# First attention of a decoder: scores computed twice from stacks of 96 rows instead of transposing the probabilities

## The chip, the cores and the metric

The kernel runs on all 8 cores of one Trainium2 chip. There is no communication between cores: core c takes batch c // 4 and, from the second half on, the 128 rows numbered c % 4 of that batch. The metric is the device time of the slowest core in microseconds (us). The engines are TensorE (PE), VectorE (DVE), ScalarE (ACT), GpSimd (POOL) and SyncE (SP), which issues the loads.

## What is computed

Two decoder layers with a layer norm behind each step. The change touches the first step alone, the causal attention with 32 heads of 32 columns and a prefix of 10 adapter rows:

```python
qkv = jnp.einsum('btc,oc->bto', x, w_attn)              # x: 512 x 1024, w_attn: 3072 x 1024
q, k, v = heads(qkv)                                    # 32 heads of 32
q, k = _apply_rope(q, cos, sin), _apply_rope(k, cos, sin)
scores = jnp.einsum('bhqd,bhkd->bhqk', q, k) / jnp.sqrt(hd)
scores = jnp.where(causal, scores, -jnp.inf)
attn = jax.nn.softmax(scores, axis=-1)
y = jnp.einsum('bhqk,bhkd->bhqd', attn, v)
ascores = jnp.einsum('bhqd,xhkd->bhqk', q, ak) / jnp.sqrt(C)    # ak, av: the prefix through w_attn
y = y + jnp.einsum('bhqk,xhkd->bhqd', gating[0] * softmax(ascores), av)
out = jnp.einsum('btc,oc->bto', y, w_proj)
x = _layernorm(x + out)                                 # then cross attention, a linear layer with LoRA, layer 1
```

## The kernel before

Every float32 operand of a large product is split in two float16 parts, high and low, and the product is taken three times (high x high, high x low, low x high). `three` does that for small products.

`stage_attention0` works on all 512 rows of its batch on each core. Heads are taken in 8 groups of 4 (`NG`, `G`). A **round** (`ROUND`) is 16 **slots**. In a slot of round r TensorE does a quarter of one 128-row tile's projection for group r (`project`, 6 matmuls of 384 columns), and beside it the attention of one **unit** u: one head of one 128-row tile of queries. Four units, the four heads of a tile, are a **window**; tiles are taken in the order 3, 0, 2, 1, so a window's keys are 512, 128, 384 and 256 long (`key_len`). Unit 0 is in slot 20 (`START`). Each engine runs through one written-out loop over slots; the order within a slot is the order of the code, and semaphores tie the engines together. There is no other scheduler.

The steps of unit u in the kernel before, each at its lag in slots:

- lag 0, two units at a time on even slots: `scores` on PE, three products for two heads side by side in row groups of 32, into one of two banks `SC`; on DVE `biased_scores`, one custom instruction that adds the mask `bias`, writes `probs` to SBUF and gives the negated row maximum `nmax`.
- lag 1: ACT takes the exponential of `probs` in place, with the sum of each row into `tot`.
- lag 3: PE `turn_probs` transposes the float32 probabilities, one transpose for each 128 keys; ACT copies the result to `pT_h` (float16).
- lag 4 (`LOW`): DVE makes `pT_l`, the PSUM bank minus `pT_h`.
- lag 5 (`ATTEND`): PE `attend`, three matmuls of 32 columns for each 128 keys.

For each window there follow `prefix_attend`, `normalise` on DVE (division by the sums; the float32 addition at L537 has both inputs in SBUF), `turn_y` and the split of its result. Each tile's q and k go from PSUM to SBUF on ACT (`evac`), are rotated on POOL (`rope`, four instructions), and two tiles at a time are transposed by PE (`turn_qk`, 4 float32 transposes) and split by ACT (`qk_hi`) and DVE (`qk_lo`). POOL also makes the low part of the weights of the rounds 2 to 7 (`weights`, L645 and L647, two instructions for each of four parts of a round). The names `p_st`, `xo`, `xoT` and `s` are staging and destination of the output projection's weights, which are split on the side (`piece`). The stages behind (`stage_dense`, `stage_layer1`) are not touched.

## Time and profile before

| | us |
|---|---|
| median of 3 runs | 641.5 |
| lowest and highest of the 3 | 637.91 and 695.14 |
| the profiled execution, device time | 636.98 |
| span of its slowest core (0) | 635.2 |
| spans of its 8 cores | 626.0 to 635.2 |
| first attention in it | about 0 to 326 |

The span runs from the first to the last instruction of the core; the device time of the same execution is 1.8 us longer. Times below are counted from the start of the span of core 0. A round of 16 slots takes 34.9 us, a slot 2.18 us on average.

### The profile page before, as it was taken

The page shows a single profiled execution, that of the slowest core. Times are in us where ns is not written, and L with a number is a line of the kernel's source. Part 1 is how long each engine was busy: PE and PEld are TensorE (multiplying, and loading weights), DVE is VectorE, ACT ScalarE, POOL GpSimd, SP SyncE. Part 2 cuts the span into 40 slices and gives each one's busy share as a digit, 9 for nine tenths or more (in the row PEclk, how much of TensorE's full clock was granted, in tenths as well). Part 3 has the DMA queues.
Part 4 walks back from the last instruction along what each step waited for, and adds up shares of the span by engine and source line. Part 5 has one row for each costly group of instructions (what it writes and reads, how often), then busy time and mean ns, then how long its engine had stood idle before and what let it go on. Part 6 is the DMA issues. An engine that isn't in the chain of part 4 may idle for free. (4 is left out here: it accounts for less than half of the span.)

```text
span 635.2 us, 13511 instructions; the slowest of 8 cores (626.0 to 635.2 us)
## 1 busy us (share of the span) xinstructions
PE 545.7 (86%) x5061; PEld 346.6 (55%) x5068; DVE 449.4 (71%) x1079; ACT 338.6 (53%) x794; POOL 270.7 (43%) x316
## 2 busy tenths in 40 slices
PE   4769999999999999997979589999997997888542
PEld 1335565666666656665544335555695675884220
DVE  3556878777868778768654888878646986785554
ACT  4446666676767676657526232222235994666030
POOL 0364647665646646131006872212235880216220
PEclk9897999999999999999979889999998999789965
DMA  8842313131231600000007235000058951659400
GB/s 221 264 151 85 118 51 90 54 108 60 74 95 28 212 39 3 2 1 3 2 2 271 67 116 232 1 2 2 0 212 313 263 210 34 233 199 178 88 1 33
DMA packets 17073, 65.33 MB, mean 103 GB/s; under 512 B 4080, under 2 KB 5488, under 8 KB 15472
## 3 DMA queue, kind: packets, MB, share of 16 engines
q1 hardware_dynamic: 16464, 61.06, 29.4%
q0 software_dynamic: 544, 3.41, 3.0%
q8 instruction: 41, 0.67, 0.4%
q14 instruction: 24, 0.20, 0.1%
HBM read 66.29 MB, written 0.52 MB: 105 GB/s over the span
## 5 line engine op out<-in xcount | busy, mean ns | idle before, releaser
L279 PE MATMUL bank<-a_w_h,xT 128*128 128x384 f16 x512 | 150.0, 338 | 14.3 <-DVE a_w_l L70 9.5
L482 ACT ACTIVATE a_probsT_h<-bank 128x512 f16<-128x512 f32 (+3 forms) x128 | 55.6, 435 | 62.5 <-PE bank L330 61.9
L279 PE MATMUL bank<-a_w_l,xT 128*128 128x384 f16 x256 | 86.7, 339 | 0.0
L279 PEld LDWEIGHTS bank<-a_w_h,xT 128*128 128x128 f16 x512 | 52.6, 103 | 47.7 <-DVE a_w_l L70 11.6
L476 ACT ACTIVATE a_probs<-a_probs,a_nmax 128x512 f32<-128x512 f32 (+3 forms) x128 | 71.8, 561 | 9.2 <-DVE a_nmax L521 9.0
L521 DVE CUSTOM_DVE_ANT_0 a_probs<-bank,a_bias 128x512 f32<-128x512 f32 (+3 forms) x128 | 57.3, 483 | 22.6 <-PE bank L320 21.2
L656 POOL TENSOR_TENSOR a_t<-a_qk,a_cos 128x256 f32<-128x256 f32 x32 | 24.3, 758 | 106.5 <-ACT a_qk L444 86.9
L70 DVE SCALAR_TENSOR_TENSOR a_probsT_l<-bank,a_probsT_h 128x512 f16<-128x512 f32 (+3 forms) x128 | 61.4, 480 | 7.4 <-ACT a_probsT_h L482 6.5
L330 PE MATMUL bank<-ident,a_probs 128*128 128x128 f32 x320 | 60.1, 286 | 1.2 <-DVE a_probsT_l L70 1.2
L330 PEld LDWEIGHTS bank<-ident,a_probs 128*128 128x128 f32 x320 | 36.3, 141 | 19.5 <-ACT a_probs L476 8.6
L254 PE MATMUL bank<-a_v_h,a_probsT_h 128*128 128x32 f16 x320 | 37.6, 178 | 5.5 <-DVE yT_l L70 5.4
L647 POOL TENSOR_TENSOR a_w_l<-a_w_st,a_w_h 128x768 f16<-128x768 f32 x24 | 40.1, 1671 | 2.0
L841 PE MATMUL bank<-de_w_h,xT 128*128 128x512 f16 x128 | 39.4, 379 | 0.0
L255 PE MATMUL bank<-a_v_l,a_probsT_h 128*128 128x32 f16 x320 | 37.0, 177 | 0.0
L256 PE MATMUL bank<-a_v_h,a_probsT_l 128*128 128x32 f16 x320 | 37.0, 177 | 0.0
L841 PE MATMUL bank<-s,yT_h 128*128 128x512 f16 x100 | 32.4, 408 | 5.2 <-DVE de_sums L1083 3.4
L254 PEld LDWEIGHTS bank<-a_v_h,a_probsT_h 128*128 128x128 f16 x320 | 29.5, 100 | 8.9 <-DVE yT_l L70 8.5
L737 POOL TENSOR_TENSOR de_rstd<-de_ve,de_half 128x1 f32<-128x1 f32 x12 | 6.6, 550 | 64.8 <-DVE de_ve L718 64.8
L279 PEld LDWEIGHTS bank<-a_w_l,xT 128*128 128x128 f16 x256 | 25.5, 100 | 10.3 <-issue 1.5
L660 POOL TENSOR_TENSOR a_t<-a_qk,a_sin 128x128 f32<-128x128 f32 x64 | 30.8, 501 | 0.0
L438 ACT ACTIVATE a_w_h<-a_w_st 128x768 f16<-128x768 f32 x32 | 26.6, 835 | 5.7 <-DMA a_w_st<-in_w_attn 5.7
L255 PEld LDWEIGHTS bank<-a_v_l,a_probsT_h 128*128 128x128 f16 x320 | 27.1, 97 | 1.3
(314 smaller groups left out, 1511.9 us busy)
## 6 DMA issues: line engine op xcount, KB each, us to landing
a_w_st<-in_w_attn SPq DMA_DIRECT2D x32, 384.0 KB, 3.5
de_p_st<-in_w_base SPq DMA_DIRECT2D x8, 512.0 KB, 4.4
s<-in_w_q SPq DMA_DIRECT2D x1, 4096.0 KB, 13.9
l_s<-in_w_xq SPq DMA_DIRECT2D x4, 1024.0 KB, 10.3
l_s<-in_w_o SPq DMA_DIRECT2D x1, 4096.0 KB, 17.2
s<-in_w_xk SPq DMA_DIRECT2D x1, 4096.0 KB, 26.4
l_s<-in_ctxT SPq DMA_DIRECT2D x1, 4096.0 KB, 15.9
l_s<-in_ctx_rows SPq DMA_DIRECT2D x1, 3072.0 KB, 11.5
```

The costliest lines, as they stand in the source:

```text
L70: return eng.scalar_tensor_tensor(out=out, in0=src, scalar=scale, in1=hi, op0=ALU.mult, op1=ALU.subtract)
L254: pe.matmul(out, lh, rh, start=start, stop=False)
L255: pe.matmul(out, lh, rl, start=False, stop=False)
L256: return pe.matmul(out, ll, rh, start=False, stop=stop)
L279: mm = pe.matmul(LIN[i % 2][:, 0:QKV], m.xT[:, i, k, int(p == 2), :], (w_l if p == 1 else w_h)[:, lg % 2, k, :], start=(n == 0), stop=(n = ...
L330: mm = pe.transpose(PT[u % 2][:, c * P:(c + 1) * P], probs[:, u % RING, c * P:(c + 1) * P], m.ident[:, :])
L476: act.activation(probs[:, u % RING, 0:n], probs[:, u % RING, 0:n], ACT.Exp, bias=nmax[:, u % RING:u % RING + 1], scale=-1.0, accum_out=tot ...
L482: act.activation(pT_h[:, u % 4, 0:n], PT[u % 2][:, 0:n], ACT.Copy).then_inc(pt_hi, 1)
L521: dve.tensor_tensor_reduce(probs[:, u % RING, 0:n], SC[u % 2][:, 0:n], bias[:, T - n:T], -1.0, BIG, ALU.add, ALU.min, nmax[:, u % RING:u % ...
L647: pool.tensor_tensor(w_l[:, lg % 2, at, :], w_st[:, at, :], w_h[:, lg % 2, at, :], ALU.subtract).then_inc(w_lo, 1)
L660: pool.tensor_tensor(o2[:, :, :, z * h:(z + 1) * h], src[:, :, :, (1 - z) * h:(2 - z) * h], sn, ALU.mult).then_inc(rope_part, 1)
L841: mm = pe.matmul(bank(n, h)[:, :], lhs(k, int(z == 2)), (rhs_l if z == 1 else rhs_h)[:, k, halves(h)], start=(i == 0), stop=(last and i == ...
```

## The change

TensorE no longer transposes the probabilities. Instead the scores are computed a second time with the keys on partitions.

- `rope_hi` (ACT) and `rope_lo` (DVE) write the high and low parts of the rotated q and k side by side in `r_p`, q as high, high, low and k as high, low, high. `stack` transposes them in float16, 16 transposes of 96 rows at a time. `stack_queries` (ACT) and `stack_keys` (DVE) copy them to `stacks`, which lies in the memory of `m.x`. One matmul over 96 rows gives all three products.
- `scores` is one matmul for each unit, into the only bank `SC`, in every slot. `biased_scores` gives the maximum (its other output, `masked`, is read by nobody).
- Once a window, `turn_max` (PE, float32) turns the four maxima into rows, and `max_rows` (ACT) writes them under the queries' stack; the keys' stack has selecting rows there, which POOL writes at the start.
- `keyed_scores` (lag 5, PE): for each 128 keys one matmul over 100 rows, and one more for the mask of the diagonal. ACT takes the exponential of the bank twice, as `pT_h` (float16) and as `exps` (float32); DVE at lag 6 subtracts one from the other. `attend` is at lag 7, on 33 columns, the last of which gives the sums.
- The prefix part: a stack of its own (`stack_prefix`), its division on DVE ahead of its transposes (`prefix_weights`), so `normalise` has one instruction less, and its last addition reads PSUM.
- `x` can be loaded into `m.x` only when the stacks have been read.

The core of the diff:

```diff
-        EXP, TURN, LOW, ATTEND = 1, 3, 4, 5
+        KEYED, LOW, ATTEND = 5, 6, 7
-        LIN, SC, PT, OB = m.ps[0:2], m.ps[2:4], m.ps[4:6], m.ps[6:8]
+        LIN, SC, QT, PT, OB = m.ps[0:2], m.ps[2], m.ps[3], m.ps[4:6], m.ps[6:8]
...
+                    if t % 2 == 0:
+                        sp.wait_ge(st_ready, ROUND * (NG - 1 + t // 2))
                     sp.dma_start(m.x[:, t, :], d["x"][t * P:(t + 1) * P, :]).then_inc(x_in, 16)
...
-                def turn_qk(lg, n):
+                def stack(lg, n):
+                    pe.wait_ge(r_lo, 2 * (TT * lg + 2 * n + 2))
+                    for z, bank in enumerate((QT, LIN[1])):
...
+                        for j in range(G):
+                            for t in range(2):
+                                src = packed(2 * n + t)[:, FIRST[z] + j * P:FIRST[z] + j * P + STACK]
+                                mm = pe.transpose(out[0:STACK, (2 * j + t) * P:(2 * j + t + 1) * P], src, ident_h[:, :])
...
                     wait(pe, biased, u)
-                    for p in range(3):
-                        for j in (u % G, u % G + 1):
...
-                def turn_probs(u):
...
+                    pe.matmul(SC[:, 0:n], stacks[0:STACK, g % 2, 0, u % G, rows_of(w)], stacks[0:STACK, g % 2, 1, u % G, 0:n],
+                              start=True, stop=True).then_inc(s_ready, 1)
+                def turn_max(w):
+                    pe.wait_ge(biased, G * (w + 1))
...
+                    pe.matmul(QT[0:FULL, 0:P], nmax[:, w % 2, :], m.ident[:, :], start=True, stop=True).then_inc(mx_ready, 1)
+                def keyed_scores(u):
...
+                    for c in range(n // P):
+                        at = slice(c * P, (c + 1) * P)
+                        own = c == n // P - 1
+                        if own:
+                            pe.matmul(PT[u % 2][:, at], mask_b[:, :], ident_b[:, :], start=True, stop=False)
+                        mm = pe.matmul(PT[u % 2][:, at], stacks[0:FULL, g % 2, 1, u % G, at], stacks[0:FULL, g % 2, 0, u % G, rows_of(w)],
+                                       start=not own, stop=True)
...
+                def rope_hi(lg, t):
...
+                    act.activation(r_p[:, t, :, 0:2 * HD].rearrange("p s (c n) -> p s c n", c=2),
...
+                        act.activation(pT_h[:, u % 4, 0:n], PT[u % 2][:, 0:n], ACT.Exp).then_inc(exp_hi, 1)
+                        wait(act, pt_lo, u - RING + 1)
+                        act.activation(exps[:, u % RING, 0:n], PT[u % 2][:, 0:n], ACT.Exp).then_inc(exp_done, 1)
...
+                def rope_lo(lg, t):
+                    dve.wait_ge(r_hi, TT * lg + t + 1)
+                    heads = r[:, t % 2, :].rearrange("p (s n) -> p s n", n=HD)
+                    dve.tensor_tensor(r_p[:, t, 0:G, 2 * HD:3 * HD], heads[:, 0:G, :], r_p[:, t, 0:G, 0:HD], ALU.subtract).then_inc(r_lo, 1)
+                    dve.tensor_tensor(r_p[:, t, G - 1:2 * G - 1, 3 * HD:P], heads[:, G:2 * G, :], r_p[:, t, G:2 * G, 0:HD], ALU.subtract)\
+                        .then_inc(r_lo, 1)
+                def stack_keys(lg, n):
+                    dve.wait_ge(stacked, 4 * lg + 2 * n + 2)
...
+                def prefix_weights(g):
+                    dve.wait_ge(as_exp, g + 1)
...
-                        split_lo(dve, pT_l[:, u % 4, 0:n], PT[u % 2][:, 0:n], 1.0, pT_h[:, u % 4, 0:n]).then_inc(pt_lo, 1)
+                        dve.tensor_tensor(pT_l[:, u % 4, 0:n], exps[:, u % RING, 0:n], pT_h[:, u % 4, 0:n], ALU.subtract)\
+                            .then_inc(pt_lo, 1)
...
+                for y in range(2):
+                    pool.tensor_scalar(stacks[STACK:FULL, y, 1, :, :], m.ident[STACK:FULL, STACK:FULL].unsqueeze(2).broadcast_to([G, G, T]),
+                                       WS, 0.0, ALU.mult, ALU.add).then_inc(selected, 1)
```

On VectorE, slots 4 to 6 of a round: the window with 512 keys begins, and the softmax of the prefix is in slot 5. Before:

```order
L521 ISA a_probs,a_nmax<-bank,a_bias 128x512
L521 ISA a_nmax 128x1
L70 SCALAR_TENSOR_TENSOR a_v_l<-bank,a_v_h 128x128
L70 SCALAR_TENSOR_TENSOR yT_l<-bank,yT_h 128x128
L70 SCALAR_TENSOR_TENSOR a_probsT_l<-bank,a_probsT_h 128x256
L532 RECIPROCAL a_rc<-a_tot 128x8
L534 TENSOR_TENSOR a_y<-bank,a_rc 128x128
L535 TENSOR_TENSOR a_ya<-bank,a_rc 128x128
L537 TENSOR_TENSOR a_y<-a_y,a_ya 128x128
L542 TENSOR_REDUCE a_anm<-bank 128x16
L544 TENSOR_TENSOR a_ab<-bank,a_anm 128x160
```

And now, from the end of slot 5's softmax on:

```order
L70 SCALAR_TENSOR_TENSOR a_avz_l<-bank,a_gate,a_avz_h 40x128
L637 TENSOR_REDUCE a_asum<-a_aprobs 128x16
L639 RECIPROCAL a_arc<-a_asum 128x16
L641 TENSOR_TENSOR a_aprobs<-a_aprobs,a_arc 128x160
L622 TENSOR_TENSOR a_r_p<-a_r,a_r_p 128x4x32
L623 TENSOR_TENSOR a_r_p<-a_r,a_r_p 128x4x32
L713 TENSOR_TENSOR a_probsT_l<-a_exps,a_probsT_h 128x256
L602 ISA a_masked,a_nmax<-bank,a_bias 128x512
L602 ISA a_nmax 128x1
L70 SCALAR_TENSOR_TENSOR yT_l<-bank,yT_h 128x128
```

The prefix's division (L637 to L641) and two subtractions of the rope (L622, L623) now stand ahead of slot 6's `LOW` and maximum; the maximum (L602) stands once in each slot, where L521 stood twice on every second; and the subtraction for the probabilities has two inputs in SBUF (`a_exps`, `a_probsT_h`), where it had `bank`.

On TensorE, slot 4 of a round, the start of the window with 512 keys, up to the attention's matmuls. Before:

```order
L320 MATMUL bank<-a_qkT_h 128x512 x2
L320 MATMUL bank<-a_qkT_l,a_qkT_h 128x512 x2
L320 MATMUL bank<-a_qkT_h,a_qkT_l 128x512 x2
L330 MATMUL bank<-ident,a_probs 128x128 x2
L254 MATMUL bank<-a_v_h,a_probsT_h 128x32
```

Now (`x` is the memory of the stacks):

```order
L350 MATMUL bank<-x 128x512
L358 MATMUL bank<-ident,a_nmax 100x128
L373 MATMUL bank<-x 128x128 x2
L372 MATMUL bank<-a_ident_b,a_mask_b 128x128
L373 MATMUL bank<-x 128x128
L279 MATMUL bank<-a_v_h,a_probsT_h 128x33
```

Six score matmuls for two units and the transposes have become one score matmul for one unit, the maxima's matmul, and the second scores (384 keys here) with the mask.

## Rows read from the trace of the kernel before

**Rows 1.** The page's first part: span, and busy time of two engines.
```profile
span 635.2 us, 13511 instructions; the slowest of 8 cores (626.0 to 635.2 us)
...
PE 545.7 (86%) x5061; PEld 346.6 (55%) x5068; DVE 449.4 (71%) x1079; ACT 338.6 (53%) x794; POOL 270.7 (43%) x316
```
**Rows 2.** Stretches: us; busy PE, PEld, DVE, ACT, POOL (count); PEclk, DMA, GB/s.
```profile
216.70:251.60 34.90, 33.80 (x379) 21.91 (x378) 27.29 (x85) 24.55 (x72) 20.84 (x28) 1.00 0.21 75
251.60:285.90 34.30, 33.73 (x378) 21.82 (x376) 23.82 (x83) 19.92 (x66) 10.13 (x20) 1.00 0.01 2
285.90:326.00 40.10, 34.53 (x387) 22.26 (x389) 28.88 (x104) 24.11 (x77) 2.28 (x4) 0.98 0.01 2
```
**Rows 3.** Timeline of PE in one round: start us, us, engine, line, operation.
```profile
150.95 0.33 PE L279 MATMUL bank<-a_w_h,xT 128*128 128x384 f16 x1
151.11 0.33 PE L279 MATMUL bank<-a_w_l,xT 128*128 128x384 f16 x1
...
151.93 0.60 PE L306 MATMUL bank<-ident,a_r 128*128 128x128 f32 x4
152.36 0.38 PE L330 MATMUL bank<-ident,a_probs 128*128 128x128 f32 x2
...
153.94 0.39 PE L320 MATMUL bank<-a_qkT_h 32*128 32x512 f16 x2
...
154.69 0.44 PE L330 MATMUL bank<-ident,a_probs 128*128 128x128 f32 x2
```
**Rows 4.** DVE's groups in four rounds, 112 to 251.6: busy us, mean ns, idle before.
```profile
L70 DVE SCALAR_TENSOR_TENSOR a_probsT_l<-bank,a_probsT_h 128x384 f16<-128x384 f32 (+3 forms) x64 | 30.7, 479 | 1.7 <-ACT a_probsT_h L482 1.4
...
L70 DVE SCALAR_TENSOR_TENSOR s<-xo,s 128x1024 f16<-128x1024 f32 x4 | 10.2, 2555 | 0.0
L537 DVE TENSOR_TENSOR a_y<-a_y,a_ya 128x128 f32<-128x128 f32 x16 | 10.1, 632 | 0.6
L70 DVE SCALAR_TENSOR_TENSOR a_qkT_l<-bank,a_qkT_h 128x512 f16<-128x512 f32 x8 | 5.5, 683 | 6.6 <-ACT a_qkT_h L449 6.6
...
L70 DVE SCALAR_TENSOR_TENSOR s<-xoT,s 128x1024 f16<-128x1024 f32 x4 | 4.9, 1220 | 0.0
...
...
L535 DVE TENSOR_TENSOR a_ya<-bank,a_rc 128x128 f32<-128x128 f32 x16 | 4.5, 280 | 0.0
```
**Rows 5.** L537 alone, in 90:250 and in 285:330: min/median/max ns, first and last start.
```profile
L537 DVE TENSOR_TENSOR a_y<-a_y,a_ya x18: 382/642/770, 97.2 to 245.2; 128x128 f32<-128x128 f32 x18
...
L537 DVE TENSOR_TENSOR a_y<-a_y,a_ya x7: 291/292/764, 288.1 to 324.9; 128x128 f32<-128x128 f32 x7
```
**Rows 6.** Timeline of DVE from 203.9: start us, us, engine, line, operation.
```profile
204.10 2.55 DVE L70 SCALAR_TENSOR_TENSOR s<-xo,s 128x1024 f16<-128x1024 f32 x1
```
**Rows 7.** Timeline of POOL in the same stretch.
```profile
203.93 1.64 POOL L647 TENSOR_TENSOR a_w_l<-a_w_st,a_w_h 128x768 f16<-128x768 f32 x1
205.54 1.80 POOL L645 TENSOR_SCALAR a_w_st<-a_w_st 128x768 f32<-128x768 f32 x1
```
**Rows 8.** POOL's two groups of the weights in the same four rounds, as rows 4.
```profile
L647 POOL TENSOR_TENSOR a_w_l<-a_w_st,a_w_h 128x768 f16<-128x768 f32 x16 | 26.3, 1645 | 1.3
L645 POOL TENSOR_SCALAR a_w_st<-a_w_st 128x768 f32<-128x768 f32 x16 | 17.5, 1096 | 1.8 <-ACT a_w_h L438 1.8
```
**Rows 9.** ACT's groups of the units in the same four rounds.
```profile
L476 ACT ACTIVATE a_probs<-a_probs,a_nmax 128x256 f32<-128x256 f32 (+3 forms) x64 | 35.9, 561 | 2.3 <-DVE a_nmax L521 2.3
L482 ACT ACTIVATE a_probsT_h<-bank 128x384 f16<-128x384 f32 (+3 forms) x65 | 28.3, 435 | 29.7 <-PE bank L330 29.3
...
L476 ACT ACTIVATION_READ_ACCUMULATOR a_probs<-a_probs,a_nmax 128x1 f32 x64 | 12.7, 199 | 0.0
...
L449 ACT ACTIVATE a_qkT_h<-bank 128x512 f16<-128x512 f32 x8 | 4.8, 597 | 10.3 <-PE bank L306 10.3
```
**Rows 10.** Timeline of PE at the start of the second round: the wait before.
```profile
45.42 1.11 PE L306 MATMUL bank<-ident,a_r 128*128 128x128 f32 x4 [4.59 <-POOL a_r L664]
```
**Rows 11.** A load of 512 KB: issues, KB each, us to landing (the page's last part).
```profile
de_p_st<-in_w_base SPq DMA_DIRECT2D x8, 512.0 KB, 4.4
```

More of the change, by code:

```diff
@@ L197, in attending, with stacked_by, turned_by @@
             return g if s % ROUND == at and 0 <= g < NG else None
+        def stacked_by(s):
+            return sum(ROUND * lg + at < s for lg in range(NG) for at in QK_AT)
+        def turned_by(s):
+            return sum(START + G * (w + 1) < s for w in range(WINS))
         def finished(s):
@@ L340, in attend, with stack_prefix @@
                         at = slice(c * P, (c + 1) * P)
-                        mm = three(OB[w % 2][:, j * HD:(j + 1) * HD], pT_h[:, u % 4, at], pT_l[:, u % 4, at],
-                                   v_h[:, g % 3, c, j * HD:(j + 1) * HD], v_l[:, g % 3, c, j * HD:(j + 1) * HD],
-                                   c == 0, c == last - 1)
+                        mm = three(OB[w % 2][:, j * HV:(j + 1) * HV], pT_h[:, u % 4, at], pT_l[:, u % 4, at],
+                                   v_h[:, g % 3, c, j, 0:HV], v_l[:, g % 3, c, j, 0:HV], c == 0, c == last - 1)
                     mm.then_inc(av_done, 1)
+                def stack_prefix(g):
+                    pe.wait_ge(ak_done, g + 1)
+                    pe.wait_ge(k_stacked, 2 * (g + 1))
+                    for j in range(G):
+                        out = LIN[1][0:STACK, j * NPRE:(j + 1) * NPRE]
+                        pe.matmul(out, pick[:, j, 2 * HD:5 * HD], ak_p[:, g % 2, 0, :], start=True, stop=False)
+                        mm = pe.matmul(out, pick[:, j, 0:STACK], ak_p[:, g % 2, 1, :], start=False, stop=True)
+                    mm.then_inc(aks_ready, 1)
                 def prefix_scores(g):
@@ L419, in _ @@
                         if s == QK_AT[0]:
-                            pe.wait_ge(const_in, 16 * 7)
-                        turn_qk(*part)
+                            pe.wait_ge(prepared, 8)
+                        stack(*part)
+                    if (g := attending(s + 1, PS_AT)) is not None:
+                        stack_prefix(g)
                     if s in COLS_AT:
@@ L490, in _ @@
                         act.wait_ge(at_ready, g + 1)
-                        wait(act, ap_done, TT * g)
-                        act.activation(apT_h[:, :, :], LIN[0][0:GP, :].rearrange("p (w n) -> p w n", w=TT), ACT.Copy)\
+                        wait(act, ap_done, TT * (g - 1))
+                        act.activation(apT_h[:, g % 2, :, :], LIN[0][0:GP, :].rearrange("p (w n) -> p w n", w=TT), ACT.Copy)\
                             .then_inc(at_hi, 1)
-                    if j == 3 and (w := window(s, 2)) is not None:
+                    if j == 1 and (w := window(s, 3)) is not None:
                         act.wait_ge(yt_ready, w + 1)
-                        rows = slice(tile_of(w) * P, (tile_of(w) + 1) * P)
-                        act.activation(m.yT_h[:, w // TT, rows], OB[w % 2][:, YT], ACT.Copy).then_inc(yt_hi, 1)
+                        act.activation(m.yT_h[:, w // TT, rows_of(w)], OB[w % 2][:, YT], ACT.Copy).then_inc(yt_hi, 1)
+                    for part in finished(s - 2):
+                        rope_hi(*part)
+                    for part in qk_part(s):
+                        stack_queries(*part)
                     if at in w_at(s) and s // ROUND + 1 < NG:
@@ L529, in normalise @@
+                    out = y[:, i, :].rearrange("p (g n) -> p g n", g=G)
+                    sums = OB[i][:, Y].rearrange("p (g n) -> p g n", g=G)
                     dve.wait_ge(av_done, G * (w + 1))
-                    dve.wait_ge(ap_done, w + 1)
-                    wait(dve, yt_ready, w - 1)
-                    dve.reciprocal(rc[:, i, :, :], tot[:, w % (2 * TT), :, :]).then_inc(o_step, 1)
-                    dve.wait_ge(o_step, base + 1)
-                    dve.tensor_tensor(four(y[:, i, :]), four(OB[i][:, Y]), over(0), ALU.mult).then_inc(o_step, 1)
@@ L535, in normalise @@
-                    dve.tensor_tensor(four(ya[:, :]), four(OB[i][:, YP]), over(1), ALU.mult).then_inc(o_step, 1)
-                    dve.wait_ge(o_step, base + 3)
-                    dve.tensor_tensor(y[:, i, :], y[:, i, :], ya[:, :], ALU.add).then_inc(y_done, 1)
+                    wait(dve, yt_ready, w - 1)
+                    dve.reciprocal(rc[:, i, :], sums[:, :, HD]).then_inc(o_step, 1)
+                    dve.wait_ge(o_step, base + 1)
+                    dve.tensor_tensor(out, sums[:, :, 0:HD], rc[:, i, :].unsqueeze(2).broadcast_to([P, G, HD]), ALU.mult)\
+                        .then_inc(o_step, 1)
@@ L669, in prefix_parts @@
-                    masked = lambda out, part: pool.tensor_tensor(out, akv[:, part, :].unsqueeze(1).broadcast_to([P, G, NPRE]),
-                                                                  bm[:, :].unsqueeze(2).broadcast_to([P, G, NPRE]), ALU.mult)
                     pool.wait_ge(z_sum, lg + 1)
+                    wait(pool, ak_done, lg)
+                    pool.tensor_scalar(ak[:, :], akv[:, 0, :], 1 / WS, 0.0, ALU.mult, ALU.add).then_inc(ak_step, 1)
+                    wait(pool, aks_ready, lg - 1)
```

256 lines of the change are left out of this document (149 added, 107 removed).

## Prediction

> **What bounds the kernel now.** First the page's busy shares: TensorE is busy 86% of the span, VectorE 71% [rows 1]. That is an average, so I next cut the first attention into its rounds with the view of stretches [rows 2]. Rounds 3 to 6, 112 to 251.6, are alike, and the last stands in the rows: 34.9 us, TensorE busy 33.8 of them at the full granted clock, VectorE 27.3, ScalarE 24.5, GpSimd 20.8. TensorE bounds the stage, but VectorE has only 7.6 us a round free. In round 7 (251.6 to 285.9) GpSimd has no more weights to split and falls to 10.1 us; from 285.9 on the projections are over, and 32 slots take 40.1 us with every engine partly idle.
>
> How much TensorE really works is read from starts, not from busy time, since its matmuls overlap [rows 3]: a 384-column float16 matmul starts every 0.16 us (0.42 ns a column), a float32 transpose every 0.11 us (four from 151.93 to 152.36), and the six score matmuls of two 512-key units take 0.75 us up to the next start, 153.94 to 154.69.
>
> **The change on TensorE.** Removed in a round: 40 transposes of probabilities, 4.4 us; scores, 8 pairs with a mean of 320 keys, (0.09 + 0.66 x 320/512) = 0.50 each, 4.0 us; 8 transposes of q and k, 0.9 us. Together 9.3. Added: scores once, 16 x 320 columns x 0.42 ns = 2.2; the same columns again with keys on partitions, 2.2; 16 masks of 128 columns at 0.055, 0.9; 32 stack transposes at 0.055, 1.8; four `turn_max`, float32 of 128 columns, not seen here as a plain matmul: at least the transpose's 0.11 and at most a 512-column pair's 0.25 each, I take 0.16, 0.7; the small matmuls of the prefix 0.3. Together 8.1. So TensorE wins 1.2 us a round, 10 us in all, if nothing makes it wait. The change moves matmuls much more than it saves them.
>
> **The change on ScalarE.** Per unit the exponential from SBUF (561 ns), its read of the sum (199) and the copy (435) become two exponentials from PSUM, about 435 each [rows 9]: 0.33 us less, 5.2 a round; the copies for q and k go, 1.2. Added are `rope_hi` (4 x 0.6 for 512 elements, as L449), `stack_queries` (2 x 1.05 for 1024, by the slope of the same rows) and `max_rows` (4 x 0.6): 6.9. ScalarE stays near 25 of 34.9 us and does not bound.
>
> **The change on VectorE, its work.** In a round [rows 4]: `qk_lo` goes (1.4), L535 goes (1.1), the last addition costs 1.2 where L537 took 2.5, and the sum of the prefix moves without cost. Added: `rope_lo`, 8 subtractions of 128 elements, 0.29 each as L537's minimum [rows 5], 2.3; `stack_keys`, 2 copies of 1024 from PSUM, between 0.68 (as L70 on 512, if 16-bit data go at double rate) and 1.2, I take 1.2, 2.4; the prefix's division and copy, about 1.0. The maximum costs the same, and `pT_l` in itself too. Net +2.0: 29.3 us a round. Still under 34.9.
>
> **The change on VectorE, the wait.** `pT_l` now reads two inputs from SBUF, and so does `rope_lo`. The trace has such instructions. L537 takes 292 ns where GpSimd is idle and a median of 642 where it works [rows 5]; its mean in the four rounds is 632 [rows 4]. The clearest case: the split of a weights' piece with 1024 elements takes 1.22 us for four of the eight and 2.55 for the other four [rows 4]. One of the long ones starts at 204.10 [rows 6], while GpSimd's L647 runs until 205.57, and ends at 206.65, 1.1 after it; the next GpSimd instruction, L645, starts at 205.54 and takes 1.80 [rows 7] where its mean is 1.10 [rows 8]. So each waits for the other's whole instruction. The Trainium skill says just that ("SBUF — State Buffer", Who interferes with whom): a VectorE instruction with two SBUF inputs and a GpSimd instruction that reads SBUF exclude each other, and the second to issue blocks until the first is done. By that rule, the trace agrees.
>
> What it costs: 25 such instructions more in a round (16 + 8 + 1). The mean wait of one that comes at any time is the sum of squares of GpSimd's durations over twice the time. In four rounds L647 gives 16 x 1.65² = 43, L645 16 x 1.10² = 19, and the remaining 40 us of GpSimd (20.84 x 4 less 44, [rows 2, 8]), the rope's, taken at 0.6 each, 40 x 0.6 = 24: 86/(2 x 139.6) = 0.31 us. L537's own excess is 0.34. 25 x 0.31 = 7.7 us. Its bounds are 0 (GpSimd always idle just then) and 25 x 0.48, L537's longest excess, 12. VectorE then wants 37 us a round, more than the 34.9 in which TensorE gets through, and takes over as the bound.
>
> **New waits around it.** There is one bank `SC` and one unit in a slot: TensorE's scores of slot s+1 wait for VectorE's maximum of slot s, and VectorE's loop cannot run ahead. Three places force VectorE to idle as well. In slot 5 `prefix_weights` waits for the exponential that ScalarE does in slot 6, behind that slot's two exponentials: about 1.2 us, behind which stand slot 6's `LOW`, its maximum, and so slot 7 on TensorE. In slots 2 and 10 `stack_keys` waits in the same slot for TensorE's slot to end, where `qk_lo` came one slot later: up to 0.8 each. I take 2 us of forced idle. Sum: 29.3 + 7.7 + 2 = 39 us a round. TensorE's saving is inside this and worth nothing. Slots 20 to 111 are 5.75 rounds with full GpSimd load: 5.75 x (39 - 34.9) = +23.6 us.
>
> **The other rounds.** Round 7: VectorE 23.8 + 2 + about 2.5 of wait + 2 of idle is 30 of 34.3, so TensorE bounds it, -1 to +2, I take 0. The end (slots 128 on): no rope, no GpSimd; the lags are 2 slots longer at 1.25 us a slot at most, and four loads of 512 KB of `x`, 4.4 us each [rows 11] and overlapping, start only after the last second scores, beside some 4 us of remaining steps: +2, between -2 and +5. The start: GpSimd first writes two blocks of 2048 elements, 2.9 us each by L645's 1.10 us for 768, ahead of the first rope, which is mostly hidden by the wait for the second tile; but the chain projection, rope, `rope_hi`, `rope_lo`, `stack` is longer than rope, `turn_qk` by 0.6 + 0.6 and by 0.9 of 16 transposes, and TensorE stands at its end: it waited 4.59 us before 45.42 [rows 10]. It comes twice. +5, between +2 and +8.
>
> **Sum.** Against the profiled execution, 636.98 us: 637 + 23.6 + 0 + 2 + 5 = 667.6, so **668 us**. The median of the three runs is 4.5 us above that execution, the lowest 0.9; I keep the sum against the execution. The measurement cannot tell 2% (13 us) from no change.
>
> **The rivals.**
>
> (a) *The wait falls into idle time.* VectorE has 7.6 us a round free, and a wait in them is free. Then rounds stay at 33.7 to 34.9, only start and end cost: 637 + 7 - 0 to 8 = 636 to 645. For it: L537's waits cost nothing that one sees now. Against: idle time lies in front of particular instructions, and each slot's maximum stands behind a `LOW`.
>
> (b) *Faster.* TensorE's own starts (96 projections at 0.16, 15.4; the 9.3 above; and some 200 small matmuls of the attention and the prefix, which I take at 7; an estimate of 32) leave some 3 us a round in which it waits; longer lags (5 and 7 for 3 and 5) could take those away together with the 1.2: 4.3 x 6.75 rounds = 29, so 637 + 7 - 29 = 615, and anything to 628. It decides where VectorE's demand stays under 31 us a round, which needs the excess per instruction under 0.1 us. The rows say three times that [rows 4, 5]. That ScalarE gets no heavier speaks for it.
>
> (c) *Much slower, by the ping-pong.* The forced waits do not fill up but add: in slots 5 to 7 about 2 us and in slots 10 to 12 about 2.5 (a `stack_keys` after the wait, a weights' piece of 1.22 and more, then `LOW` and the maximum, all before TensorE's slot 12). With those a round takes 41.5: 5.75 x 6.6 + 7 = +45, 682; with the long end of start and end 690.
>
> (d) By the instruction order the transposes are really gone and the second scores there, so the change does what it says.
>
> A rule of the Trainium skill would make VectorE's own work smaller ("VectorE: DVE Perf Modes", Why PSUM operands drop a tier: 16-bit data from PSUM may still go two elements a cycle). By it `stack_keys` costs 0.65 instead of 1.2, and the sum would be 6 us lower, 662; no row here has a 16-bit source in PSUM.
>
> **How the numbers follow.** Forecast, VectorE-bound rounds (650 to 680): 0.50. (a): 0.24. (b): 0.14. (c), over 680: 0.12. The range leaves out (b) and the far end of (c): 630 to 690. Slower by over 2% is the forecast and (c), 0.62; within, (a), 0.24; faster, (b), 0.14.
>
> **What would show it.** Right: the stretches of rounds 2 to 5 show VectorE busy over 95% and 38 to 40 us long, TensorE's idle time before the scores ended by the maximum (L602), the group of `pT_l` (L713) with a mean near 0.8 us where L70 had 0.48, and round 7 close to 34. Wrong: L713 near 0.49, or rounds of 34 with TensorE waiting for nobody; then (a) or (b). If rounds exceed 40 with VectorE idle, (c). The forecast fails altogether if VectorE's waits lie where it had nothing else to do.

## The result, and the profile after

The changed kernel takes 698.05 us (median of 4 runs, 691.51 to 716.61) where the kernel before takes 641.38 (4 runs on the same chip, 637.91 to 695.14). Some executions of either kernel fall into a slower state of the chip, and every ratio here compares the others alone: 1.083, 95% interval 1.075 to 1.091. The kernel is slower by 53 us in that comparison and by 57 in the medians, where 31 us were forecast; 668 us and the range up to 690 were too low.

Where the time went is best read by stage. The marks are the starts of ScalarE's copy of q and k of a round's last tile (L444 before, L502 after) and the last `turn_y`. From the timelines, median of the eight cores, us ("round" is the mean of rounds 3 to 6; the runs e1 to e12 are those of the next section):

```
                        start  rounds 1-6  (round)  round 7   end   attention
before                   41.1     208.0    (34.9)     34.3    39.3    323.4
after                    46.5     241.8    (40.7)     35.0    52.0    375.2
e1  prefix back          47.3     231.1    (38.5)     34.1    50.7    364.1
e2  stacks later         46.2     238.2    (40.0)     34.7    50.5    369.3
e3  GpSimd light         46.9     212.3    (35.5)     34.7    50.9    344.1
e4  warm end             46.7     241.9    (40.7)     35.0    55.4    379.0
e5  two banks            47.2     243.4    (40.9)     36.2    50.2    376.4
e6  e1 + e2 + e5         46.1     233.2    (39.8)     34.4    52.3    366.0
e7  before, light        41.6     207.4    (34.9)     34.3    40.2    323.3
e8  e1 + e3              46.0     208.4    (35.0)     34.1    50.3    338.6
e9  e1 + weights moved   47.2     223.7    (37.6)     34.8    49.5    355.0
e10 after, end cut       46.4     242.4    (40.7)     35.0    43.8    367.9
e11 before, end cut      41.6     207.7    (34.9)     34.3    36.4    321.2
e12 e1 + e2 + moved      45.2     215.9    (36.1)     33.6    51.2    345.4
```

The attention loses 51.8 us: 5.4 in the start, 33.8 in rounds 1 to 6, 0.7 in round 7, 12.7 in the end. Behind it stand 307.8 us before, 314.8 after and 308.2 in e1, which has the same code there as after, so that part is not followed up. Up to the end e10 is the changed kernel as it stands, and it has the same start and rounds, 46.4 and 40.7.

The page's first part, to be held against [rows 1], and the stretches of core 1 that answer to [rows 2] (us; busy PE, PEld, DVE, ACT, POOL; PEclk, DMA, GB/s): three rounds, round 7, the end.

```profile
span 701.8 us, 14122 instructions; the slowest of 8 cores (683.6 to 701.8 us)
...
PE 559.1 (80%) x5292; PEld 367.1 (52%) x5292; DVE 484.4 (69%) x1145; ACT 354.6 (51%) x730; POOL 283.8 (40%) x318
```
```profile
125.30:165.40 40.10, 32.79 (x406) 22.98 (x405) 32.23 (x90) 26.30 (x63) 22.51 (x28) 1.00 0.23 67
206.20:247.10 40.90, 34.18 (x406) 23.76 (x406) 31.49 (x91) 26.42 (x63) 22.25 (x28) 0.96 0.23 66
247.10:287.90 40.80, 34.23 (x406) 23.79 (x406) 31.93 (x91) 26.39 (x63) 22.17 (x28) 0.96 0.05 15
287.90:322.90 35.00, 32.73 (x407) 23.47 (x408) 25.59 (x90) 22.10 (x56) 12.22 (x20) 1.00 0.01 2
322.90:376.00 53.10, 43.23 (x439) 28.84 (x437) 31.19 (x110) 27.35 (x72) 3.04 (x8) 0.80 0.11 36
```

A round is 6 us longer, and no engine is full in it: TensorE 84%, VectorE 77%, ScalarE 65%, GpSimd 54%. VectorE is not the bound that the forecast had made of it. TensorE's clock is a small part of it: the first of these rounds kept the full clock, the second had 3.4 us at half clock, and they differ by 0.8 us. A round in which everybody waits suggests a chain of waits, and its links stand in the waits of four rounds, 125.3 to 287.9 (us in total, times, longest):

```profile
ACT a_probsT_h L556 <- PE bank L373: 35.5, 24, 4.4
POOL a_w_st L759 <- ACT a_w_h L496: 31.8, 12, 3.6
...
DVE a_r_p L622 <- ACT a_r_p L512: 17.7, 12, 2.0
PE bank L350 <- DVE a_nmax L602: 14.4, 12, 1.7
...
PEld bank L419 <- DVE a_aprobs L641: 8.8, 4, 2.2
```

VectorE's groups in the same rounds, for [rows 4], and GpSimd's, for [rows 8]:

```profile
L713 DVE TENSOR_TENSOR a_probsT_l<-a_exps,a_probsT_h 128x128 f16<-128x128 f32 (+3 forms) x64 | 43.8, 685 | 3.9 <-ACT a_exps L558 3.8
...
L622 DVE TENSOR_TENSOR a_r_p<-a_r,a_r_p 128x128 f16<-128x128 f32 x16 | 8.3, 516 | 17.7 <-ACT a_r_p L512 17.7
L623 DVE TENSOR_TENSOR a_r_p<-a_r,a_r_p 128x128 f16<-128x128 f32 x16 | 5.9, 371 | 0.0
L641 DVE TENSOR_TENSOR a_aprobs<-a_aprobs,a_arc 128x160 f32<-128x160 f32 x4 | 5.5, 1375 | 0.1
L630 DVE COPY x<-bank 96x1024 f16<-96x1024 f16 x8 | 5.5, 687 | 1.4 <-PE bank L339 1.4
...
L70 DVE SCALAR_TENSOR_TENSOR s<-xo,s 128x1024 f16<-128x1024 f32 x4 | 4.8, 1211 | 0.0
```
```profile
L761 POOL TENSOR_TENSOR a_w_l<-a_w_st,a_w_h 128x768 f16<-128x768 f32 x16 | 29.0, 1810 | 1.3
...
L759 POOL TENSOR_SCALAR a_w_st<-a_w_st 128x768 f32<-128x768 f32 x16 | 14.7, 917 | 31.8 <-ACT a_w_h L496 31.8
```

`pT_l` takes 0.685 us where [rows 4] had 0.479: an excess of 0.21, not 0.31. In the end, with GpSimd idle, the two forms take the same (0.69 us for 512 elements, 0.42 for 256), so all of it is excess. The split of the pieces (`s<-xo,s`) went the other way: 2.555 us in [rows 4], 1.211 here. It no longer meets GpSimd, which gives VectorE back 1.3 us a round that the forecast had left in.

Where in a round the time goes is seen from the distances between the slots' first projection matmuls (L279 before, L306 after), rounds 3 to 6, median of the cores, us:

```
slot      0    1    2    3    4    5    6    7    8    9   10   11   12   13   14   15
before 1.88 2.63 1.86 2.39 2.27 2.76 2.00 1.99 2.53 2.65 1.82 2.13 1.79 2.42 1.82 1.96
after  1.75 1.41 2.73 3.63 2.70 1.61 5.11 2.75 1.83 1.49 3.36 4.00 2.78 1.57 1.73 2.16
e1     1.75 1.41 2.70 3.92 2.72 1.61 1.96 2.41 2.00 1.49 3.47 4.48 3.17 1.57 1.74 2.03
e3     1.75 1.41 2.69 2.35 2.82 1.61 3.81 2.27 1.84 1.49 2.52 3.37 2.35 1.57 1.73 1.84
e12    1.75 1.41 2.69 2.76 2.88 1.61 1.96 2.41 1.84 1.49 3.55 3.14 2.77 1.57 1.73 2.53
```

Seven slots are shorter than before; 2, 3, 6 and 10 to 12 are longer by 9.6 us together, 3.1 of it slot 6. Here is that slot in one round, from the timelines of VectorE, GpSimd, TensorE and ScalarE (start us, us, the wait before in brackets):

```profile
220.64 0.34 DVE L70 SCALAR_TENSOR_TENSOR a_avz_l<-bank,a_gate,a_avz_h 40x128 f16<-40x128 f32 x1
221.93 0.32 DVE L637 TENSOR_REDUCE a_asum<-a_aprobs 128x16 f32<-128x160 f32 x1 [0.95 <-ACT a_aprobs L562]
...
222.57 1.38 DVE L641 TENSOR_TENSOR a_aprobs<-a_aprobs,a_arc 128x160 f32<-128x160 f32 x1
...
224.62 0.68 DVE L602 CUSTOM_DVE_ANT_0 a_masked<-bank,a_bias 128x512 f32<-128x512 f32 x1
```
```profile
222.14 1.64 POOL L761 TENSOR_TENSOR a_w_l<-a_w_st,a_w_h 128x768 f16<-128x768 f32 x1
```
```profile
224.01 0.62 PE L419 MATMUL bank<-ident,a_aprobs 128*40 128x128 f32 x4 [1.82 <-DVE a_aprobs L641]
...
225.36 0.61 PE L350 MATMUL bank<-x 96*128 96x512 f16 x1 [0.73 <-DVE a_nmax L602]
```
```profile
226.32 0.38 ACT L556 ACTIVATE a_probsT_h<-bank 128x256 f16<-128x256 f32 x1 [4.42 <-PE bank L373]
```

VectorE waits 0.95 us for ScalarE's exponential of the prefix, which stands behind two of the units. Then its division of 160 elements lasts 1.38 us: GpSimd's subtraction runs from 222.14 to 223.78, and the division ends 0.17 after it (it takes 0.32 in the end, at 339.56 below, with GpSimd idle). The Trainium skill ("SBUF — State Buffer", Who interferes with whom) has the rule that a VectorE instruction with two SBUF inputs and a GpSimd instruction that reads SBUF exclude each other. The trace agrees: the division had to wait for the subtraction's end. TensorE waits 1.82 us for the division, then 0.73 for the maximum behind it, and ScalarE 4.42 for TensorE. Three engines stand still for one.

The end has its own pattern. TensorE in one slot of it, then VectorE and ScalarE:

```profile
343.66 3.60 PE L430 MATMUL bank<-qb,ones 128*128 128x512 bf16 x8
347.05 0.31 PE L350 MATMUL bank<-x 96*128 96x128 f16 x1
```
```profile
339.56 0.32 DVE L641 TENSOR_TENSOR a_aprobs<-a_aprobs,a_arc 128x160 f32<-128x160 f32 x1
...
347.58 0.29 DVE L602 CUSTOM_DVE_ANT_0 a_masked<-bank,a_bias 128x128 f32<-128x128 f32 x1 [2.75 <-PE bank L350]
```
```profile
347.94 0.60 ACT L556 ACTIVATE a_probsT_h<-bank 128x512 f16<-128x512 f32 x1 [3.56 <-PE bank L373]
```

While TensorE does the context sums (3.60 us, at half clock), VectorE is idle for 2.75 us and ScalarE for 3.56. In the kernel before the same eight matmuls take 1.90 us at the full clock, and VectorE is supplied:

```profile
296.29 1.90 PE L377 MATMUL bank<-qb,ones 128*128 128x512 bf16 x8 [0.76 <-DVE a_apT_l L70]
```
```profile
296.38 0.67 DVE L70 SCALAR_TENSOR_TENSOR a_probsT_l<-bank,a_probsT_h 128x512 f16<-128x512 f32 x1
296.98 0.27 DVE L521 CUSTOM_DVE_ANT_0 a_probs<-bank,a_bias 128x128 f32<-128x128 f32 x1
...
297.60 0.67 DVE L70 SCALAR_TENSOR_TENSOR a_probsT_l<-bank,a_probsT_h 128x512 f16<-128x512 f32 x1
```

### The profile page after: what moved, and what is told of

Read it like the earlier page. It is cut to its first block and busy times, and to the rows that moved or that the text cites. A ratio compares the mean times of both kernels' runs of the same rounds, so it can differ in the third digit from the quotient of the medians.

```text
span 701.8 us, 14122 instructions; the slowest of 8 cores (683.6 to 701.8 us)
## 1 busy us (share of the span) xinstructions
PE 559.1 (80%) x5292; PEld 367.1 (52%) x5292; DVE 484.4 (69%) x1145; ACT 354.6 (51%) x730; POOL 283.8 (40%) x318
## 5 line engine op out<-in xcount | busy, mean ns | idle before, releaser
L306 PE MATMUL bank<-a_w_h,xT 128*128 128x384 f16 x512 | 152.1, 342 | 19.6 <-DVE a_w_l L70 7.4
L713 DVE TENSOR_TENSOR a_probsT_l<-a_exps,a_probsT_h 128x512 f16<-128x512 f32 (+3 forms) x128 | 81.5, 637 | 10.5 <-ACT a_exps L558 10.0
L306 PE MATMUL bank<-a_w_l,xT 128*128 128x384 f16 x256 | 87.6, 342 | 0.0
L306 PEld LDWEIGHTS bank<-a_w_h,xT 128*128 128x128 f16 x512 | 52.3, 102 | 55.9 <-issue 13.3
L602 DVE CUSTOM_DVE_ANT_0 a_masked<-bank,a_bias 128x512 f32<-128x512 f32 (+3 forms) x128 | 61.8, 483 | 23.7 <-PE bank L350 22.7
L350 PE MATMUL bank<-x 96*128 96x512 f16 (+3 forms) x128 | 40.6, 318 | 25.1 <-DVE a_nmax L602 24.2
L558 ACT ACTIVATE a_exps<-bank 128x512 f32<-128x512 f32 (+3 forms) x128 | 55.7, 435 | 0.0
L373 PE MATMUL bank<-x 100*128 100x128 f16 x320 | 46.9, 227 | 0.1
L759 POOL TENSOR_SCALAR a_w_st<-a_w_st 128x768 f32<-128x768 f32 x24 | 22.3, 931 | 45.5 <-ACT a_w_h L496 45.5
L622 DVE TENSOR_TENSOR a_r_p<-a_r,a_r_p 128x128 f16<-128x128 f32 x32 | 14.4, 449 | 36.5 <-ACT a_r_p L512 36.5
L279 PE MATMUL bank<-a_v_h,a_probsT_h 128*128 128x33 f16 x320 | 38.4, 181 | 0.2 <-DVE a_probsT_l L713 0.2
L281 PE MATMUL bank<-a_v_h,a_probsT_l 128*128 128x33 f16 x320 | 37.5, 179 | 0.0
L280 PE MATMUL bank<-a_v_l,a_probsT_h 128*128 128x33 f16 x320 | 37.5, 178 | 0.0
L774 POOL TENSOR_TENSOR a_t<-a_qk,a_sin 128x128 f32<-128x128 f32 x64 | 33.8, 547 | 0.0
L373 PEld LDWEIGHTS bank<-x 100*128 100x128 f16 x320 | 30.2, 102 | 5.6 <-issue 0.6
```

Of the source, the lines that this page charges most:

```text
L279: pe.matmul(out, lh, rh, start=start, stop=False)
L280: pe.matmul(out, lh, rl, start=False, stop=False)
L281: return pe.matmul(out, ll, rh, start=False, stop=stop)
L306: mm = pe.matmul(LIN[i % 2][:, 0:QKV], m.xT[:, i, k, int(p == 2), :], (w_l if p == 1 else w_h)[:, lg % 2, k, :], start=(n == 0), stop=(n = ...
L350: pe.matmul(SC[:, 0:n], stacks[0:STACK, g % 2, 0, u % G, rows_of(w)], stacks[0:STACK, g % 2, 1, u % G, 0:n], start=True, stop=True).then_i ...
L373: mm = pe.matmul(PT[u % 2][:, at], stacks[0:FULL, g % 2, 1, u % G, at], stacks[0:FULL, g % 2, 0, u % G, rows_of(w)], start=not own, stop=True)
```

## The experiments

Twelve runs, on more than one chip. The kernel before took 641.8 us beside e1 to e4, 658.2 beside e5 to e8, 643.95 beside e9 to e11 and 657.15 beside e12, so ratios are against those; the chip of e5 to e8 differs from the first mainly behind the attention (e7's attention is 323.3 us, as before's, its end 40.2 for 39.3), so the stage times of the table compare throughout.

**e1, the prefix division back behind the attention.**

```
 prefix_values(g)
-prefix_weights(g)                       # sum, 1/sum, aprobs *= 1/sum in slot PT_AT - 1
+# tensor_reduce(asum) in slot PT_AT + 1; 1/sum and its product on OB[:, YP] in normalise
-pe.wait_ge(as_done, g + 1)              # turn_prefix_probs
+pe.wait_ge(as_exp, g + 1)
```

> The changed kernel with one part undone: the prefix is again divided in normalise (one more VectorE instruction there, L537's addition with two inputs in SBUF), not ahead of its transposes. Theory S (the round is stretched by waits in series, in slots 6, 10 and 11, and 2 and 3, with VectorE 22% idle): TensorE's slot 6, 5.1 us in the changed kernel, falls to about 2.8, a round from 40.8 to about 38.4, the whole by some 15 us. Theory V (VectorE's work with GpSimd's exclusion is the bound, as forecast): VectorE's work stays within 0.5 us a round, so the round stays at 40 to 41 and the whole within 4 us.

684.8 us, ratio 1.065 (1.057 to 1.074). Slot 6 went from 5.11 to 1.96 us, the round from 40.7 to 38.5: the division ahead of the transposition is the cause of slot 6's stall, and its 2.2 us a round are a part of the change that buys nothing.

**e2, the copies of the stacks one slot later.**

```
-for part in qk_part(s): stack_queries(*part) / stack_keys(*part)    # last in the slot
+for part in qk_part(s - 1): stack_queries(*part)                    # ScalarE, first in the next slot
+for part in qk_part(s - 1): stack_keys(*part)                       # VectorE, behind its maximum
```

> The changed kernel, with both copies of the stacks (stack_queries, stack_keys) one slot later than TensorE's transposes, on VectorE behind that slot's maximum. The same instructions, only their order is different. Theory S: slots 10 and 11 (3.4 and 4.0 us) lose 2 us together, slots 2 and 3 (2.7 and 3.6) 0.5 to 1; a round 38, the whole some 15 us less. Theory V: the same work, a round within 0.5 us of 40.8.

688.05 us, ratio 1.069 (1.062 to 1.076). Slot 3 lost 1.1 us, slots 10 to 12 became 0.9 longer together, the round lost only 0.75: a miss for the size expected, and for the place. On top of e9 (see e12) the same edit gained 1.4 a round.

**e3, GpSimd light.** GpSimd's two instructions for the weights' low part work on 4 of 384 columns; most of that low part is left out.

```
-at = slice(n * WK, (n + 1) * WK)
+at, few = slice(n * WK, (n + 1) * WK), slice(0, 4)      # and [:, at, few] in both instructions
```

> The changed kernel, with GpSimd's two instructions for the low part of the weights of rounds 2 to 7 done on 4 of 384 columns: it leaves out most of that low part. GpSimd then works about 10 us a round, not 22. It takes away most of the mutual exclusion. Theory V: VectorE's instructions with two SBUF inputs fall to their own length, and the round to 34 to 35.5, as round 7 has it; the whole 33 us less. Theory S: of the 5.6 us a round that these instructions wait, some 2 to 3 are in series; a round 38 to 39, the whole 12 to 18 us less.

668.6 us, ratio 1.037 (1.028 to 1.045), rounds of 35.5. A round of core 0, and `pT_l` in four of them (columns as above):

```profile
224.50:259.90 35.40, 32.26 (x407) 23.20 (x406) 27.30 (x91) 26.04 (x63) 13.23 (x28) 1.00 0.05 16
```
```profile
L713 DVE TENSOR_TENSOR a_probsT_l<-a_exps,a_probsT_h 128x128 f16<-128x128 f32 (+3 forms) x64 | 35.6, 556 | 5.2 <-ACT a_exps L558 5.2
```

GpSimd is the least busy engine, yet 9 us less of its work a round give 5.2 us of the round. By the means of four rounds VectorE is busy 27.4 us for 31.9, and still idle for 8.0 us of a round, where the changed kernel had 8.7.

**e4, a warm end.** 75 idle matmuls of 384 columns in the end, in three of four slots, to keep TensorE's clock up.

```
+if s >= NG * ROUND + 5 and j and (u := unit(s, KEYED)) is not None:
+    for _ in range(5): pe.matmul(QT[:, P:4 * P], m.xT[:, 0, 0, 0, :], w_h[:, 0, 0, :], ...)
```

> The changed kernel with 5 more matmuls of 384 columns (results unused, 0.16 us each at full clock) in three slots of four from slot 133 to 152. Theory C (the end, 52 us against 39.3 before, is long because TensorE's clock is at half there, 17 of 49 us): the clock stays at 1.0 and the end falls to 45 or less. Theory S (it is long because scores, maximum, LOW and the exponentials wait for each other): the end stays at 50 to 56 even at full clock.

700.3 us, ratio 1.091 (1.084 to 1.098), end 55.4 us for 52.0. The granted clock in it rose from 0.80 to 0.94 and won nothing net. The added matmuls are some 12 us of TensorE's time, so this run does not clear the clock: what the clock gave may have gone into them. The clock's share is taken up under e10 and e11.

**e5, two banks for the scores.** TensorE may score one unit ahead.

```
-wait(pe, biased, u)
-pe.matmul(SC[:, 0:n], ...)
+wait(pe, biased, u - 1)
+pe.matmul((QT, SC)[u % 2][:, 0:n], ...)     # turn_max moves to PT[0], max_rows behind the exponentials
```

> The changed kernel, with the score sums of even and odd units in two PSUM banks (the bank of the stacked queries and the old one), so that TensorE may score one unit ahead of VectorE's maximum; the maxima's transposition goes to the first bank of the keyed scores, and ScalarE puts the rows of maxima behind its exponentials of the slot. Theory B (the one bank, by which TensorE and VectorE wait for each other once a slot, sets the end and costs in the rounds as well): the end, 52.0 us in the changed kernel, falls to 41-46 (39.3 before the change), the rounds lose 0.5 to 1.5 us each of 40.7, and the time comes to 675-687. Rival P (in the end it is TensorE's own work per slot, at a clock that has fallen, that paces the scores): the end stays at 50 to 53, and the time at 692-700.

708.6 us beside 658.2 (no interval was obtained for this pair); rounds 40.9, end 50.2. In the end my theory B fell: it expected 41 to 46 us, and 50.2 is hardly shorter than the 50.5 and 50.9 that e2 and e3 have with one bank. For the rounds the run decides nothing. Slots 3 and 6 became shorter, 2.38 and 4.69 us, but the second bank is that of the stacks, and slots 2 and 10 became longer, 3.57 and 4.30.

**e6, e1, e2 and e5 at once.**

> The changed kernel with three edits at once: the prefix division back behind the attention, the copies of the stacks one slot later on their engines, and two banks for the scores. If the waits that they remove lie at different places of the round, their gains add: 13 (first) + 10 (second) + what two banks give alone (theory B 10 to 22, rival P 0 to 5): 653-675 by B, 670-680 by P. If what is left, GpSimd's exclusion and lateness, takes over each time, the rounds stay at 38 or above and the time at 675 or above.

695.5 us, ratio 1.058 (1.053 to 1.063), rounds of 39.8, longer than e1's alone: the gains did not add. Slots 2, 10 and 11 are the long ones, 3.57, 4.48 and 4.80 us, the first two close to e5's; so e5's part probably takes back what the others give (e1 and e2 without it were not run).

**e7, the kernel before, with GpSimd light** (most of the weights' low part left out, as in e3).

> The kernel before the change, with GpSimd's two instructions for the low part of the projection's weights on 4 of 384 columns (most of that low part is left out, as in the run of the changed kernel with the same edit, which gained 29 us). Theory V (the change made the rounds sensitive to GpSimd, since VectorE's and ScalarE's work now stands in the chain between GpSimd's ropes and TensorE; before, TensorE's own 34 us a round covered it): the kernel before gains 0 to 6 us (rounds 34.0 to 34.9). Rival G (GpSimd costs every version of the kernel the same): it gains 20 or more, rounds under 32.

658.2 us, ratio 1.002 (0.999 to 1.005); rounds 34.9, slot for slot as before. The same relief that gave the changed kernel 29 us (31 of its attention) gives this one nothing. So the change did not just add work: it took the cover from work that had cost nothing.

**e8, e1 and e3 together** (leaves out most of the weights' low part).

> The changed kernel with the prefix division back behind the attention and with GpSimd's low-part instructions on 4 of 384 columns (leaves out most of that low part). Alone they gave 2.2 and 5.2 us a round. If the prefix chain waits for other things than GpSimd, slot 6 falls from 3.8 to 2 us and the rounds go to 33.5-34.5 (below the kernel before, 34.9), the time to 655-660. If TensorE's own work is then the bound (about 33.5 a round by the sums), no less than 33.5. If they share one cause, the rounds stay at 35-35.5 and the time at 665 or above.

676.6 us, ratio 1.030 (1.025 to 1.034), rounds of 35.0: the expected 33.5 to 34.5 was missed by half a us. With both causes gone the rounds cost what they cost before, and TensorE's 1.2 us of saving is still not to be seen. A round of core 7:

```profile
183.90:218.80 34.90, 32.49 (x407) 23.25 (x406) 28.94 (x97) 26.04 (x62) 13.41 (x28) 1.00 0.25 77
```

TensorE is busy 1.3 us less than in [rows 2], and the round has the same length.

**e9, e1 with the weights' steps at other slots.**

```
-W_FIRST, W_AT = (5, 9, 10, 11), (1, 5, 7, 10)
+W_FIRST, W_AT = (5, 9, 10, 11), (1, 4, 8, 12)
```

> The changed kernel with the prefix division back behind the attention (rounds 38.5 us), and the four steps for the next round's weights (load, ScalarE's high part, GpSimd's low part one slot later) in slots 1, 4, 8, 12 of a round and not 1, 5, 7, 10, so that GpSimd has no weights ahead of the ropes of slots 8 and 12. Theory O (GpSimd costs time because its ropes come late, behind its own weights): the rounds fall to 36-37.5 and the time by 6-15 us against the prefix division alone. Theory X (GpSimd costs time because VectorE's instructions last longer beside its two-operand ones, wherever these stand): the rounds stay at 38-39.

675.2 us, ratio 1.048 (1.040 to 1.057); rounds 37.6, attention 9 us shorter than e1's. Moving the weights' steps is worth 0.9 us in each of rounds 3 to 6, and more in the first two. The rope of the third tile is done half a slot earlier, so its lateness is the likely cause, but ScalarE's high part of the weights moved as well, and the run does not tell the two apart. The other 2.5 between e9 and e8 go only when GpSimd's weights go.

**e10 and e11, the end cut**, in the changed kernel and in the one before: 14 of 16 matmuls of the context sums and 28 of 42 of the output projection left out (most of these sums, and the projection's low-part products).

```
-for k in range(KT): mm = pe.matmul(LIN[h], m.ones, m.qb[:, k, ...], ...)
+mm = pe.matmul(LIN[h], m.ones, m.qb[:, 0, ...], start=True, stop=True)
-pe.matmul(LIN[h], m.yT_h[:, k, 0:P], m.s1l[:, k, cols], ...)
-pe.matmul(LIN[h], m.yT_l[:, k, 0:P], m.s1h[:, k, cols], ...)
```

> The changed kernel with 14 of the 16 matmuls of the context sums and 28 of the 42 matmuls of the output projection in the end left out (leaves out most of the context sums and the projection's low-part products). By the trace they are 5.3 us and 11.3 us of summed durations, some 5.3 and 6 us of TensorE's time. Theory R (with the scores only one unit ahead, nothing is queued on VectorE and ScalarE while TensorE does such work, so in the end it adds in full): the end goes from 52.0 to 40-44 us. Theory L (the end is long for its waits between the engines, into which this work falls): it stays above 48.

> The same cut in the kernel before the change (leaves out most of the context sums and the projection's low-part products). Theory R, which holds that before the change this work was hidden by scores, exponentials and transposes that stood ready: the end goes from 39.3 to 36 or more. If it adds in full there as well: 39.3 to 28-31, and then the reason for the longer end is not in how this work is hidden.

The end of the changed kernel falls from 52.0 to 43.8 us, that of the kernel before from 39.3 to 36.4 (ratios 1.072, 1.064 to 1.080, and 0.993, 0.990 to 0.997). The ends, core 0 of e10 and core 6 of e11:

```profile
324.20:368.20 44.00, 35.02 (x397) 25.73 (x395) 30.61 (x109) 27.18 (x71) 3.04 (x8) 0.71 0.11 37
```
```profile
285.90:321.20 35.30, 28.67 (x347) 19.26 (x347) 28.57 (x104) 24.01 (x76) 2.28 (x4) 0.90 0.01 2
```

The same cut is worth 8.2 us after and 2.9 before: a difference of 5.3. It is not cover alone, because the cut changed TensorE's clock as well. In e11 the end depends on the core: 33.4 us on the one that kept the full clock, 35.0 on the three with 6.8 us at half clock, 37.8 to 37.9 on the four with 13.7, with the same instructions. Cores 3 and 0 of it:

```profile
284.70:318.10 33.40, 26.28 (x346) 17.76 (x346) 28.49 (x104) 23.90 (x76) 2.29 (x4) 1.00 0.01 1
283.60:321.50 37.90, 31.30 (x346) 20.24 (x346) 28.59 (x104) 24.08 (x76) 2.29 (x4) 0.82 0.00 1
```

At the full clock the cut is then worth 5.9 us before, and the difference only 2.3. The changed kernel has 20 us of its end at half clock, e10 25, the kernel before about 1. So the timelines above show that work is no longer covered, but not how much of the 12.7 us that is: the clock has a part in the 5.3.

The clock is also a candidate for the longer end as a whole. e1 shows the same on the changed side, 52.4 us on core 0 and 49.5 on core 2:

```profile
313.10:365.50 52.40, 43.39 (x437) 28.97 (x437) 32.42 (x123) 27.04 (x71) 3.03 (x8) 0.80 0.11 37
316.90:366.40 49.50, 40.53 (x439) 26.85 (x437) 32.40 (x123) 27.01 (x71) 3.03 (x8) 0.87 0.11 35
```

Core 0 has 20.5 us at half clock, core 2 has 13.0. Both runs give 0.3 to 0.4 us of time for 1 us at half clock. For the 19 us that the changed end has more than the one before, that is an estimate of 6 to 7 of the 12.7 us. In the rounds the clock falls right behind waits of TensorE. If it does so in the end too, its share is a part of what the waits cost and no cause beside them; that was not followed.

**e12, the three edits that gain**: e1, e2's copies, e9's slots.

> The changed kernel with the three edits that each gained alone: the prefix division back (rounds 40.7 to 38.5 us), the weights' steps at slots 1, 4, 8, 12 (38.5 to 37.6 on top of it), the stacks' copies one slot later (40.7 to 39.95 alone); one score bank, as in the changed kernel. If the third gain lies at a place of its own (slot 3, 3.9 us), the rounds come to 36.6-37, the time to 665-672. If what is left is GpSimd's hold on VectorE, it takes over there too, as in the run with two banks (39.8 a round): rounds 37.5 or more, time 673 or more.

680.3 us, ratio 1.033 (1.030 to 1.035); rounds 36.1, better than expected. A round of core 4:

```profile
190.10:226.20 36.10, 33.06 (x405) 23.15 (x405) 29.83 (x97) 26.53 (x63) 22.21 (x28) 1.00 0.26 75
```

Of the versions that compute everything it is the best with the new scores, 5 percentage points better than the change as made, and slower than the kernel before, by 22 us of attention. The end, 51.2 us, is untouched by it.

## Why the prediction was wrong

The sign was right, and so was the price, VectorE beside GpSimd. Two terms of the sum were too small, and the step that gave one of them was of the wrong kind.

- **"VectorE ... takes over as the bound", 39 us a round, +23.6: this step failed.** VectorE is busy 31.5 us of 40.9, 77% and not over 95%. The sum of demands (29.3 + 7.7 + 2) came near the round's length by luck.

  Its parts: an excess of 0.21 us on `pT_l`, 0.23 on L622, 0.08 on L623 (own times 0.29) and 1.05 on L641, together 16 x 0.21 + 4 x 0.31 + 1.05 = 5.6 us a round and not 7.7. The upper bound of 0.48 for one wait was also too low; my own rows had 1.33, the split of the pieces. Without the excess VectorE's work is 26 us a round and not 29.3: the copy of the keys takes 0.69 us and not the 1.2 that I took (1.0 a round), and the pieces gave back 1.3. The Trainium skill ("VectorE: DVE Perf Modes", Why PSUM operands drop a tier) lets 16-bit data from PSUM go at the double rate. The trace agrees: 0.69 us, where the prediction's estimate by that rule was 0.65.

  By demand alone a round would have stayed near TensorE's 34. It took 40.7 because waits lie in series (rope, high part, low part, stack; exponential, division, transposition, scores, maximum), so that a delay of VectorE reaches TensorE: e1 takes one delay of 1.05 us and its waits out of slot 6 and gains 2.2 us a round, e3 takes 4.5 us from VectorE's busy time and gains 5.2.

  That is the mechanism of rival (c), the ping-pong, to which I gave 0.12. Its places were partly right: slots 5 to 7 grew by 2.7 us (it said 2), 10 to 12 by 4.4 (it said 2.5), 2 and 3 by 2.1 (not named by it), and others shrank. Its 41.5 us a round is luck in part, since it holds 37 us of VectorE's demand where 31.9 were found, and 8.7 idle. What stood against the forecast was in my own text: three forced waits in series leave no single engine as the bound.
- **The end, +2 (at most +5): mis-sized, it was +12.7.** I counted the longer lags and the loads, not what each engine has in hand while TensorE does the context sums and the projection. The timelines show VectorE and ScalarE without work there. e10 and e11 differ by 5.3 us in what that work costs, cover and clock together; the other 7.4 remain between the two cut ends. By the maxima's times in these runs 1.9 to 4.3 of them are there at units 110 and 111 and about 6 at unit 117, that is in the slots that still hold the last stacks and the prefix of the last round; but neither e1, e2, e3 nor e5 moved the end by more than 1.8, and which link it is stays open. That TensorE would fall to half clock for 20 us of the end was in no term of mine; it is a part of the 12.7, by the estimate under e11 about half.
- **Start, +5, and round 7, 0:** 5.4 and 0.7. Where TensorE stands at the end of a known chain, adding the chain's new links gave the right number, though no run tests them one by one; and with GpSimd at 12.2 us instead of 22 the changed round is nearly as long as the old.
- **TensorE's saving of 1.2 us a round, worth nothing:** its busy time falls by 1.0 in round 7 and 1.3 in e8, and no round is shorter for it.
- **GpSimd as the price:** right, and larger than thought: without most of its weights' work a round is 5.2 us shorter, where the forecast had a round only 4.1 us longer in all. e3 and e8 put the rounds back to 35.5 and 35.0. In e1, 3.5 us a round are left of it: 0.9 go with the place of the weights' steps (e9), the other 2.5 I put down to the holding of VectorE and what follows from that, which no run separates further.

The range failed with two terms at once. 23.6 was the middle of a forecast whose neighbour (c) began at 45, and the end's bounds, -2 to +5, came from adding its steps, without asking what covered them before.
